# An audio tower on eight cores: weight splits cut into steps on three engines, a smaller first transfer, a ones column made on chip, and a new weave of the orders

## The chip, the cores and the metric

One Trainium2 chip, eight cores, the same program on each. The 32 batches are shared out, four to a core; the weights go to every core, but each core holds only the feed-forward expert that its batches use. Nothing passes between the cores. The metric is the device time of the slowest core in microseconds, the median of several runs.

## The reference, cut to what matters

Each batch of 375 x 64 passes five stages, here with their shapes.

```python
h = conv_token(x)                       # 9 taps, 64 -> 128 channels, 367 tokens; window norm, tanh, relu
h = h + attn0(layernorm(h))             # two 128->512->(256, 128) MLPs give keys/queries and embeddings; softmax
h = h + ffn0(layernorm(h))              # layernorm, 128x128, one expert 128->512->128 with gelu, 128x128, gelu
h = h + attn1(layernorm(h))             # 8 heads of 16, softmax over 367 tokens
h = h + moe(layernorm(h))               # router, top 2 of 8 experts 128->256->128 with gelu, weighted sum
...
    embs = jnp.einsum('bnh,dh->bnd', jax.nn.relu(jnp.einsum('bnd,hd->bnh', x, We1) + be1), We2) + be2
    kq = jnp.einsum('bnh,kh->bnk', jax.nn.relu(jnp.einsum('bnd,hd->bnh', x, Wk1) + bk1), Wk2) + bk2
```

Some products need more precision than one pass of TensorE's rounded format gives. For those the weight and the activation are each split into a rounded high part and the rest, and three products are added: high by high, high by low, low by high.

## The kernel before, in words

**Tiling.** A batch's 367 tokens stand as three chunks of 124 (`CH`, `TP`), 372 columns in all (`NT`). Two lanes (`ab_lanes`) of buffers hold two batches at a time: batches 0 and 2 in lane 0, 1 and 3 in lane 1; in the rows below a trailing `_0` or `_1` is the lane. Each lane has three banks of PSUM, `P`; the last stage has two, `PC`.

**Streams.** For each engine the work of a batch is three streams of named steps: `a` (convolution, first attention, first feed-forward), `b` (second attention), `c` (mixture of experts). `a0.hid0` is step `hid0` of stream `a` for batch 0. The table `ORDER` is written out, one list per engine, and `weave` issues the steps in that order; an engine runs them strictly in order, each after its semaphore waits. So a step that waits holds up everything behind it on its engine.

**Weight splits.** The weights to be split arrive in `WS` (1024 columns for the first attention, `k1` and `e1`; 1024 for `qk`; 2048 for `w1`) and, for the first feed-forward, in `FW` (512 columns). High parts go to `WH` and `F1H`, rests to `WL` and `F1L`. Before, ScalarE rounds the first 1024 columns in one instruction as the first thing it does (L1011, step `a0.split_hid`), VectorE subtracts them in one (L1192); GpSimd does both for the other three parts (L613, L615, L625, L627).

**The start.** SyncE issues the transfers in one queue: the two halves of batch 0's `x`, then the first 896 columns of `W` (convolution, identity, ones; 448 KB), small columns and rows, batch 1's `x`, then the rest. VectorE squares and sums the window of batch 0 (`E1t`, L502 to L505), TensorE adds over channels by a product with the ones column (L695), GpSimd takes the root (`power`, L589), ScalarE's tanh takes the scaled convolution (L1017), VectorE adds the bias and makes the layer norm's moments (L1199 and on), GpSimd their inverse root, VectorE the normalised `NA` (L1207), TensorE turns it (L713), and the hidden layers follow (`a.hid`, L679 to L681). GpSimd also presets three tiles for each lane with `b.presets`: `KZ`, `V` and `M` (L641 to L644).

**The second attention.** `b.qk` makes queries and keys; GpSimd finishes `Q` (L658, L661) and VectorE the keys `KZ` (L1332). 24 products of scores (L865) are each reduced to a maximum by VectorE (L1348); the maxima are turned (L874) and added into `Q` (L1359); then 24 transposed products (L904, steps `b.st`) go through ScalarE's exponential (L1110).

Of the kernel before, what the change touches and what calls it, by code (L numbers as in the profile page):

```python
# [82 lines left out]
W_FIRST, W_A, S_FIRST = W_AT["ones"][1], W_AT["next"][1], S_AT["e1"][1]  # L83
# [6 lines left out]
        b0.presets a0.window a0.root a1.window a1.root a0.rstd1 b1.presets a1.rstd1 a0.split_fc1 b0.split_qk  # L90
        c0.split_w1 a0.rstd2 a1.rstd2 b0.rstd1 b0.qk0 b1.rstd1 b0.qk1 b0.qk2 b0.qk3 b1.qk0 b1.qk1 b1.qk2
        b1.qk3 b0.rstd2 a2.window a2.root a2.rstd1 b1.rstd2 a3.window a3.root a3.rstd1 a2.rstd2 a3.rstd2
        b2.rstd1 b2.qk0 b3.rstd1 b2.qk1 b2.qk2 b2.qk3 b3.qk0 b3.qk1 b3.qk2 b3.qk3 b2.rstd2 b3.rstd2
    """.split(),
    "tensor": """
        a0.window a0.conv a0.conv/1 a0.conv/2 a1.window a1.conv a1.conv/1 a1.conv/2 a0.turn1 a0.hid0
        a0.hid0/e a0.hid1 a0.hid1/e a0.hid2 a0.hid2/e a0.hid3 a0.hid3/e a0.queries a0.queries/1 a0.queries/2
# [4 lines left out]
        a1.attend/2 a0.fc1_0 a0.fc1_1 a0.fc1_2 a0.fc1_3 a0.fc2 a0.fc2/1 a0.fc2/2 a0.fc2/3 a1.turn2 a0.last
        a1.attn a1.fc1_0 a1.fc1_1 a1.fc1_2 a1.fc1_3 a1.fc2 a1.fc2/1 a1.fc2/2 a1.fc2/3 b0.turn1 a1.last
        b0.qk0 b0.qk0/k b0.qk1 b0.qk1/k b0.qk2 b0.qk2/k b0.qk3 b0.qk3/k b0.values b1.turn1 b0.s0 b0.s0/1
        b0.s1 b0.s1/1 b0.s2 b0.s2/1 b0.s3 b0.s3/1 b0.s4 b0.s4/1 b0.s5 b0.s5/1 b0.s6 b0.s6/1 b1.qk0 b0.s7
# [1441 lines left out]
```

## Time and profile before

| what | value |
|---|---|
| runs, median (lowest to highest) | 369.58 us (367.91 to 369.83) |
| the profiled execution | 370.14 us |
| its span on the slowest core, 6 | 368.3 us |
| spans of the eight cores | 365.0 to 368.3 us, all at a granted clock of 0.94 to 0.95 |

The span runs from the first to the last instruction on one core; the 1.8 us between it and the execution's time lie around it. All rows are of core 6. Times in the rows are microseconds from the span's start. PE is TensorE, DVE is VectorE, ACT is ScalarE, POOL is GpSimd, SP is SyncE.

### The profile page before, as it was taken

To read this page: it belongs to the slowest core of one execution; us is meant where nothing else is said; L and a number is where in the kernel's file an instruction comes from. 1 tells how busy PE (TensorE), PEld (TensorE's weight loads), DVE (VectorE), ACT (ScalarE), POOL (GpSimd) and SP (SyncE) were. 2 spreads that over 40 slices of the span, in tenths; PEclk is the share of its full clock that TensorE was granted. 3 is DMA by queue.
4 is the path that set the end of the run, shared out by engine and by line. 5 is a ranking of instruction groups with operands and counts; after the bars stand their busy time and mean duration, and the time that the engine had idled before them with its cause. 6 is when DMAs were issued, how large, how long until landed. Compare 5 with 4: busy or idle time off the path is not lost.

```text
span 368.3 us, 5320 instructions; the slowest of 8 cores (365.0 to 368.3 us)
## 1 busy us (share of the span) xinstructions
PE 318.6 (86%) x1964; PEld 258.9 (70%) x1964; DVE 223.1 (61%) x637; ACT 185.2 (50%) x385; POOL 83.2 (23%) x106
## 2 busy tenths in 40 slices
...
DMA packets 3330, 7.57 MB, mean 21 GB/s; under 512 B 428, under 2 KB 2408, under 8 KB 3048
## 3 DMA queue, kind: packets, MB, share of 16 engines
...
## 4 chain that ended last, share of the span: by engine, by line
PE 50%; DVE 19%; issue 13%; ACT 8%; POOL 5%; DMA 2%; SPq 1%; DVEq 0%; POOLq 0%; ACTq 0%
PE P L740 5%; PE PC L991 5%; DVE KZ L1332 4%; DVE MX L1348 4%; PE P L865 3%; PE P L679 3%; PE P L991 3%; PE P L888 3%; PE P L680 3%; PE P L681 3%; PE P L750 3%; DVE HC L1437 2%; DMA WS<-in_split_w 2%; PE P L904 2%; PE P L809 2%
## 5 line engine op out<-in xcount | busy, mean ns | idle before, releaser
L1348 DVE TENSOR_REDUCE MX<-P 124x1 f32<-124x367 f32 x96 | 44.9, 530 | 4.3 <-PE P L865 4.1
L1110 ACT ACTIVATE ET<-P 124x372 f32<-124x372 f32 (+1 forms) x96 | 40.7, 492 | 13.3 <-PE P L904 11.7
L1139 ACT ACTIVATE G<-PC,C 128x372 f32<-128x372 f32 x48 | 27.1, 576 | 28.4 <-PE PC L681 27.9
L865 PE MATMUL P<-KZ,Q 128*124 128x372 f32 x96 | 33.8, 419 | 5.2 <-DVE V L1339 4.5
L991 PE MATMUL PC<-W,G 128*124 128x128 f32 x288 | 37.3, 274 | 0.9 <-ACT G L1139 0.9
L991 PEld LDWEIGHTS PC<-W,G 128*124 128x124 f32 x288 | 35.4, 186 | 1.8 <-ACT G L1139 1.2
L904 PE MATMUL P<-Q,KZ 128*124 128x372 f32 (+1 forms) x96 | 33.3, 397 | 2.5 <-ACT ET L1110 1.9
L589 POOL TENSOR_TENSOR smA<-smA,EXPO 124x3 f32<-124x3 f32 (+1 forms) x12 | 12.1, 1011 | 89.6 <-DVE smA L1256 62.0
L589 POOL TENSOR_TENSOR smB<-smB,EXPO 124x3 f32<-124x3 f32 x8 | 7.4, 929 | 108.0 <-DVE smB L1168 108.0
L865 PEld LDWEIGHTS P<-KZ,Q 128*124 128x124 f32 x96 | 19.8, 213 | 12.7 <-DVE MX L1348 6.0
L1090 ACT ACTIVATE QKR<-P,C 128x372 fp32r<-128x372 f32 x32 | 18.9, 590 | 17.5 <-PE P L681 14.1
L904 PEld LDWEIGHTS P<-Q,KZ 128*124 128x124 f32 (+1 forms) x96 | 17.3, 191 | 13.7 <-ACT ET L1110 10.4
L1437 DVE SCALAR_TENSOR_TENSOR HC<-PC,CB,HC 124x128 f32<-124x128 f32 x72 | 20.8, 344 | 7.4 <-PE PC L991 7.0
L1332 DVE SCALAR_TENSOR_TENSOR KZ<-QKR,C,QKF 64x372 fp32r<-64x372 f32 x32 | 24.4, 764 | 1.3 <-ACT QKF L1091 0.9
L679 PE MATMUL PC<-XHc,WH 128*128 128x372 f32 x48 | 19.2, 399 | 3.6 <-DVE HC L1437 2.0
L740 PE MATMUL P<-K,W 128*128 128x372 f32 x64 | 21.5, 479 | 0.3 <-ACT K L1027 0.3
L888 PE MATMUL P<-ET,V 124*32 124x372 f32 (+1 forms) x192 | 19.4, 525 | 0.9 <-ACT ET L1110 0.9
L1219 DVE SCALAR_TENSOR_TENSOR KQL<-P,C,KQH 128x372 fp32r<-128x372 f32 x8 | 4.8, 603 | 23.9 <-ACT KQH L1039 23.9
L1091 ACT ACTIVATE QKF<-P,C 128x372 f32<-128x372 f32 x32 | 18.9, 592 | 0.0
L661 POOL TENSOR_TENSOR Q<-QKR,QKF 128x372 fp32r<-128x372 f32 x16 | 16.9, 1054 | 1.3
L706 PE MATMUL P<-W,XX 128*124 128x128 f32 x120 | 17.0, 307 | 0.0
L740 PEld LDWEIGHTS P<-K,W 128*128 128x128 f32 x64 | 11.7, 190 | 6.8 <-ACT K L1027 0.9
...
## 6 DMA issues: line engine op xcount, KB each, us to landing
...
```

Source lines behind the costliest of these rows:

```text
L589: g.tensor_tensor(y, x, EXPO[0:TP, at:at + x.shape[1]], ALU.pow).then_inc(done.sem, 1)
L679: pe.matmul(o, wt[0], xt[0], start=True, stop=False)
L740: mm = pe.matmul(l.P[:, 2 * i, 0:NT], w("k2", 2 * j + i), l.K1[:, j, :], start=(j == 0), stop=(j == 3))
L865: pe.matmul(l.P[0:TP, (1 + u) % 3, 0:NT], chunk(l.Q[:, h // 2, :], c), l.KZ[:, h, :], start=True, stop=True).then_inc(l.s1_mm.sem, 1)
L888: mm = pe.matmul(l.P[32 * j:32 * j + 32, 0, 0:NT], l.V[0:keys(k), k, 4 * q + j, :], l.ET[0:keys(k), (4 * q + j) % ET_HEADS, k, :], start=( ...
L904: pe.matmul(l.P[0:keys(k), st_bank(i), 0:NT], chunk(l.KZ[:, h, :], k, keys(k)), l.Q2[:, h // 2, :], start=True, stop=True).then_inc(l.st_m ...
L991: mm = pe.matmul(tm((e + 1) % 2, k.PC)[:, c, :], chunk(k.G1[:, (2 * e + j) % 4, :], c), w("w2", 2 * e + j), start=(j == 0), stop=(j == 1))
L1110: s.activation(l.ET[0:rows, h % ET_HEADS, k, :], l.P[0:rows, st_bank(i), 0:NT], ACT.Exp, scale=FACTOR).then_inc(l.exp1.sem, 1)
L1139: s.activation(k.G1[:, t % 4, :], k.PC[:, bank, 0:NT], ACT.Gelu, bias=col("b1", t))\
L1332: last = v.scalar_tensor_tensor(out=l.KZ[r, 2 * p + i, :], in0=l.QKR[r, at + 1, :], scalar=col("kneg")[r, :], in1=l.QKF[r, at + 1, :], op0 ...
L1348: v.tensor_reduce(l.MX[:, u // CH, u % CH:u % CH + 1], l.P[0:TP, (1 + u) % 3, 0:L], AX.X, ALU.max)\
L1437: last = v.scalar_tensor_tensor(out=k.HC[:, c, :], in0=tm((e + 1) % 2, k.PC)[:, c, :], scalar=k.CB[:, c, e:e + 1], in1=k.HC[:, c, :], op0= ...
```

## The change

Five parts.

1. **Splits as a stream `s`.** ScalarE now makes all high parts, in six steps, and its first step is `a0.tanh` instead of a split. VectorE subtracts the first 1024 columns in two steps of 512, after `a0.scale1` and after `a0.turn1`. GpSimd subtracts the rest in seven pieces of 512 columns, spread through its list. TensorE waits for the pieces it needs.
2. **Transfers.** The first transfer of `W` holds the convolution alone (640 columns, 320 KB), the identity has one of its own, and no ones columns are sent.
3. **The ones column** is set on chip by GpSimd (`ONE`); a second new tile, `WARM`, is set to zero, and the function `warm` that would read it is not called.
4. **Presets in two steps**, `b.presets` (`KZ`) and `b.presets/1` (`V`, `M`); both `KZ` presets now come first on GpSimd.
5. **All four lists of `ORDER` are new.**

```diff
-W_FIRST, W_A, S_FIRST = W_AT["ones"][1], W_AT["next"][1], S_AT["e1"][1]
+W_CONV, W_FIRST, W_A, S_FIRST = W_AT["conv"][1], W_AT["ident"][1], W_AT["next"][1], S_AT["e1"][1]
...
-        a0.split_hid a0.tanh a0.turn1 a1.tanh a0.hid0 a0.hid0/e a0.hid1 a0.hid1/e a0.hid2 a0.hid2/e a0.hid3
+        a0.tanh s0.k1 a0.turn1 s0.e1 s0.fc1 a0.hid0 a0.hid0/e a0.hid1 a1.tanh a0.hid1/e a0.hid2 a0.hid2/e
...
-            sp.dma_start(W[:, 0:W_FIRST], weights[:, 0:W_FIRST]).then_inc(first_loaded.sem, 16)
+            sp.dma_start(W[:, 0:W_CONV], weights[:, 0:W_CONV]).then_inc(first_loaded.sem, 16)
+            sp.dma_start(W[:, W_CONV:W_FIRST], weights[:, W_CONV:W_FIRST]).then_inc(small_loaded.sem, 16)
...
+            def lower(lo, src, hi, ready):
+                g.wait_ge(hi_split.sem, ready)
+                g.tensor_tensor(lo, src, hi, ALU.subtract).then_inc(lo_split_g.sem, 1)
+
+            def pool_s(b):
+                yield "s.fc1"
+                lower(F1L[:, :], FW[:, 0:H0], F1H[:, :], 3)
+                for i in range(2):
+                    yield f"s.qk/{i}"
+                    r = slice(S_FIRST + i * 4 * D, S_FIRST + (i + 1) * 4 * D)
+                    lower(WL[:, r], WS[:, r], WH[:, r], 4)
+                for i in range(4):
+                    yield f"s.w1/{i}"
+                    r = slice(W1_AT + i * W1_PART, W1_AT + (i + 1) * W1_PART)
+                    lower(WL[:, r], WS[:, r], WH[:, r], hi_split.per)
...
-                    mm = pe.matmul(tm(0, l.P)[:, c, 0:1], chunk(l.S8, c), w("ones")[:, 0:1], start=True, stop=True)
+                    mm = pe.matmul(tm(0, l.P)[:, c, 0:1], chunk(l.S8, c), ONE[:, :], start=True, stop=True)
...
                 yield "a.conv"
+                if b == 0:
+                    pe.wait_ge(first_loaded.sem, 16)
...
+            def act_s(b):
+                half = S_FIRST // 2
+                yield "s.k1"
+                s.wait_ge(hid_loaded.sem, 16)
+                s.activation(WH[:, 0:half], WS[:, 0:half], ACT.Copy).then_inc(hi_split.sem, 1)
...
+                yield "s.fc1"
+                s.wait_ge(ffw_loaded.sem, 16)
+                s.activation(F1H[:, :], FW[:, 0:H0], ACT.Copy).then_inc(hi_split.sem, 1)
...
-            s.wait_ge(small_loaded.sem, 32)
-            run_streams(ORDER["scalar"], act_a, act_b, act_c)
+            s.wait_ge(consts_set.sem, 2)
+            run_streams(ORDER["scalar"], act_a, act_b, act_s, act_c)
...
+            def dve_s(b):
+                for i in range(2):
+                    yield f"s.hid/{i}"
+                    r = slice(i * 4 * D, (i + 1) * 4 * D)
+                    v.wait_ge(hi_split.sem, i + 1)
+                    v.tensor_tensor(WL[:, r], WS[:, r], WH[:, r], ALU.subtract).then_inc(lo_split_v.sem, 1)
```

**What stands in a row now.** In the order rows, a line number is that of the file the rows are from, and `x2` is two alike in a row. First ScalarE at the start of the program, before:

```order
L1011 ACT_TABLE_LOAD
L1011 ACTIVATE WH<-WS 128x1024
L1017 ACTIVATE TOK_0<-P_0,smA_0 124x128 x3
L1022 ACTIVATE XHa_0<-P_0 128x372
L1017 ACTIVATE TOK_1<-P_1,smA_1 124x128 x3
L1027 ACTIVATE K1_0<-P_0,C 128x372
L1033 ACTIVATE E1t_0<-P_0,C 128x372
```

and after:

```order
L1026 ACT_TABLE_LOAD
L1026 ACTIVATE TOK_0<-P_0,smA_0 124x128 x3
L1088 ACTIVATE WH<-WS 128x512
L1031 ACTIVATE XHa_0<-P_0 128x372
L1091 ACTIVATE WH<-WS 128x512
L1095 ACTIVATE F1H<-FW 128x512
L1038 ACTIVATE K1_0<-P_0,C 128x372
L1044 ACTIVATE E1t_0<-P_0,C 128x372
L1038 ACTIVATE K1_0<-P_0,C 128x372
L1026 ACTIVATE TOK_1<-P_1,smA_1 124x128 x3
```

The table load and the tanh of batch 0 come ahead of every split, the splits fall between the turns and the hidden layers, and the tanh of batch 1 moved behind three activations of batch 0's hidden layers. GpSimd from the first root on (`smA` is where roots go, L589 before and L598 after), before:

```order
L589 TENSOR_TENSOR smA_0<-smA_0,EXPO 124x3
L502 TENSOR_TENSOR E1t_1<-XX_1 128x382
L503 TENSOR_TENSOR E1t_1<-E1t_1 128x376
L504 TENSOR_TENSOR E1t_1<-E1t_1 128x372
L505 TENSOR_TENSOR E1t_1<-E1t_1 64x372
L589 TENSOR_TENSOR smA_1<-smA_1,EXPO 124x3
L589 TENSOR_TENSOR smA_0<-smA_0,EXPO 124x3
L641 MEMSET KZ_1 128x2976
L642 MEMSET V_1 124x24x15
L643 MEMSET V_1 124x24
L644 MEMSET M_1 124x1536
L589 TENSOR_TENSOR smA_1<-smA_1,EXPO 124x3
```

and after, where the two `KZ` presets stand ahead of these rows:

```order
L598 TENSOR_TENSOR smA_0<-smA_0,EXPO 124x3
L507 TENSOR_TENSOR E1t_1<-XX_1 128x382
L508 TENSOR_TENSOR E1t_1<-E1t_1 128x376
L509 TENSOR_TENSOR E1t_1<-E1t_1 128x372
L510 TENSOR_TENSOR E1t_1<-E1t_1 64x372
L598 TENSOR_TENSOR smA_0<-smA_0,EXPO 124x3
L624 TENSOR_TENSOR F1L<-FW,F1H 128x512
L598 TENSOR_TENSOR smA_1<-smA_1,EXPO 124x3 x2
L648 MEMSET V_0 124x24x15
L649 MEMSET V_0 124x24
L650 MEMSET M_0 124x1536
L624 TENSOR_TENSOR WL<-WS,WH 128x512 x2
```

Batch 0's inverse root no longer stands behind batch 1's root, and no preset follows it; a split of `FW` that waits for ScalarE stands between it and batch 1's root. VectorE in the second attention of batches 0 and 1, from the last keys of batch 0 on, before:

```order
L1339 TENSOR_TENSOR V_0<-P_0,ROW 124x24x16
L1348 TENSOR_REDUCE MX_0<-P_0 124x1 x11
L1321 TENSOR_TENSOR XLb_1<-P_1,XHb_1 128x372
L1348 TENSOR_REDUCE MX_0<-P_0 124x1 x11
L1332 SCALAR_TENSOR_TENSOR KZ_1<-QKR_1,C,QKF_1 64x372 x2
L1348 TENSOR_REDUCE MX_0<-P_0 124x1 x2
L1332 SCALAR_TENSOR_TENSOR KZ_1<-QKR_1,C,QKF_1 64x372 x2
L1354 TENSOR_SCALAR M_0<-MX_0 124x24
L1332 SCALAR_TENSOR_TENSOR KZ_1<-QKR_1,C,QKF_1 64x372 x2
L1359 TENSOR_TENSOR Q_0<-P_0,Q_0 128x372 x4
L1332 SCALAR_TENSOR_TENSOR KZ_1<-QKR_1,C,QKF_1 64x372 x2
```

and after:

```order
L1362 TENSOR_TENSOR XLb_1<-P_1,XHb_1 128x372
L1373 SCALAR_TENSOR_TENSOR KZ_0<-QKR_0,C,QKF_0 64x372 x2
L1380 TENSOR_TENSOR V_0<-P_0,ROW 124x24x16
L1389 TENSOR_REDUCE MX_0<-P_0 124x1 x24
L1373 SCALAR_TENSOR_TENSOR KZ_1<-QKR_1,C,QKF_1 64x372 x2
L1395 TENSOR_SCALAR M_0<-MX_0 124x24
L1373 SCALAR_TENSOR_TENSOR KZ_1<-QKR_1,C,QKF_1 64x372 x2
L1400 TENSOR_TENSOR Q_0<-P_0,Q_0 128x372 x4
L1373 SCALAR_TENSOR_TENSOR KZ_1<-QKR_1,C,QKF_1 64x372 x4
```

The 24 maxima of batch 0 now run in one piece, and two pairs of batch 1's keys instead of three come ahead of `Q_0`. Of the places that have no rows here, the prediction uses these, in step names: GpSimd's `a2.window` now comes ahead of `b0.rstd2`, `b1.qk0` ahead of `b0.qk2`, and `s0.w1/3` after `b0.qk3`; VectorE's `b0.turn1` comes ahead of `a1.last`, and `c1.e6` and `c1.e7` after `b3.maxT/3`; ScalarE's `c0.q2` and `c0.p3` come ahead of `a3.exp`, which puts two more table loads there (14 in the program, 12 before); TensorE's `c2.turn2` comes two score products earlier.

## Rows read from the trace of the kernel before

**Rows 1.** The page: busy time of each engine, and the chain that ended last

```profile
PE 318.6 (86%) x1964; PEld 258.9 (70%) x1964; DVE 223.1 (61%) x637; ACT 185.2 (50%) x385; POOL 83.2 (23%) x106
...
PE 50%; DVE 19%; issue 13%; ACT 8%; POOL 5%; DMA 2%; SPq 1%; DVEq 0%; POOLq 0%; ACTq 0%
```

**Rows 2.** Waits of TensorE: who waited <- for whom, us in total, times, longest

```profile
PE P L713 <- DVE NA L1207: 7.4, 1, 7.4
PE P L695 <- DMA W<-in_weights: 7.1, 1, 7.1
PE P L865 <- DVE V L1339: 4.5, 3, 3.2
...
PE P L695 <- POOL E1t L505: 1.9, 2, 1.5
...
PE P L679 <- DVE XLb L1321: 1.2, 1, 1.2
...
PE PC L679 <- DVE XLc L1399: 0.9, 1, 0.9
```

**Rows 3.** Timeline, 0 to 31 us: start, duration, engine, line, tiles, count, [idle before <-releaser]

```profile
5.58 0.54 DVE L505 TENSOR_TENSOR E1t<-E1t 64x372 f32<-64x372 f32 x1
...
8.36 6.25 PE L706 MATMUL P<-W,XX 128*124 128x128 f32 x30
...
13.65 1.28 ACT L1011 ACT_TABLE_LOAD   x1 [13.65 <-DMA WS<-in_split_w]
...
14.95 1.06 ACT L1011 ACTIVATE WH<-WS 128x1024 fp32r<-128x1024 f32 x1
...
15.91 0.86 ACT L1017 ACTIVATE TOK<-P,smA 124x128 f32<-124x128 f32 x3
16.04 1.23 DVE L1192 TENSOR_TENSOR WL<-WS,WH 128x1024 fp32r<-128x1024 f32 x1 [5.23 <-ACT WH L1011]
17.18 0.55 DVE L1199 TENSOR_TENSOR TOK<-TOK,ROW 124x384 f32<-124x384 f32 x1
...
19.61 1.69 POOL L589 TENSOR_TENSOR smA<-smA,EXPO 124x3 f32<-124x3 f32 x2 [6.00 <-DVE smA L1181]
21.24 2.58 POOL L641 MEMSET KZ<- 128x2976 f32 x1
21.33 4.59 DVE L1207 TENSOR_SCALAR NA<-HA,mvA,smA 124x128 f32<-124x128 f32 x3 [1.80 <-POOL smA L589]
...
25.98 0.88 PE L713 MATMUL P<-W,NA 124*128 124x124 f32 x3 [7.44 <-DVE NA L1207]
...
28.29 0.65 PE L679 MATMUL P<-XHa,WH 128*128 128x372 f32 x1 [1.42 <-DVE XLa L1214]
```

**Rows 4.** The same view at 74.74 us: three such instructions of VectorE

```profile
74.74 0.86 DVE L1262 TENSOR_SCALAR NA<-HA,mvA,smA 124x128 f32<-124x128 f32 x3 [1.44 <-POOL smA L589]
```

**Rows 5.** Windows of 4 us: busy PE, PEld, DVE, ACT, POOL (count); granted clock, DMA

```profile
28.00:32.00 4.00, 3.71 (x12) 3.75 (x13) 2.74 (x12) 1.84 (x4) 1.44 (x3) 0.50 0.01 4
...
100.00:104.00 4.00, 3.19 (x8) 2.03 (x8) 3.97 (x10) 0.00 (x0) 0.00 (x0) 0.50 0.00 0
```

**Rows 6.** Timeline, 94 to 125 us: maxima, keys, first exponentials of batch 0

```profile
100.68 4.99 DVE L1348 TENSOR_REDUCE MX<-P 124x1 f32<-124x367 f32 x11
...
111.97 1.92 DVE L1332 SCALAR_TENSOR_TENSOR KZ<-QKR,C,QKF 64x372 fp32r<-64x372 f32 x2
...
114.94 1.22 DVE L1332 SCALAR_TENSOR_TENSOR KZ<-QKR,C,QKF 64x372 fp32r<-64x372 f32 x2
...
116.29 1.85 DVE L1332 SCALAR_TENSOR_TENSOR KZ<-QKR,C,QKF 64x372 fp32r<-64x372 f32 x2
...
120.86 1.22 ACT L1110 ACTIVATE ET<-P 124x372 f32<-124x372 f32 x3 [1.37 <-PE P L904]
```

**Rows 7.** Timeline at 274 us, VectorE: one expert's sum into the result

```profile
274.33 0.87 DVE L1437 SCALAR_TENSOR_TENSOR HC<-PC,CB,HC 124x128 f32<-124x128 f32 x3
```

**Rows 8.** Timeline of ScalarE, 203 to 212 us: ahead of batch 3's first exponential

```profile
207.66 0.57 ACT L1045 ACTIVATE K<-P,smA 124x367 f32<-124x367 f32 x1 [4.24 <-DVE smA L1233]
```

More of the change, by code:

```diff
@@ L89 @@
     "gpsimd": """
[L90 to L93, printed above, removed]
+        b1.presets b0.presets a0.window a0.root a1.window a0.rstd1 s0.fc1 a1.root a1.rstd1 b0.presets/1
@@ L102 @@
[L102 to L105, printed above, removed]
-        b0.s7/1 b0.s8 b1.qk0/k b0.s8/1 b0.s9 b1.qk1 b0.s9/1 b0.s10 b1.qk1/k b0.s10/1 b1.qk2 b1.qk2/k b0.s11
@@ new lines @@
+        a2.conv/1 b1.st6/1 a2.conv/2 b1.st6/2 b1.st7 c0.turn2 b1.st7/1 b1.st7/2 c0.router b1.av1 b1.av1/1
+        b1.av1/2 b1.ctx a2.turn1 c0.first a2.hid0 a2.hid0/e a2.hid1 b1.ctxT a2.hid1/e a2.hid2 c0.combT
+        a2.hid2/e a2.hid3 b1.proj a2.hid3/e a2.queries a2.queries/1 a2.queries/2 a2.queries/3 c0.bias c0.p0
+        a2.keys a3.window a3.conv a3.conv/1 a3.conv/2 a2.keys/1 c0.e0 a2.keys/2 c0.e0/1 c0.e0/2 a2.keys/3
+        a2.emb c0.q0 a2.emb/1 a3.turn1 c0.p1 c0.e1 c0.e1/1 c0.e1/2 c0.q1 a3.hid0 a2.emb/2 a3.hid0/e a3.hid1
@@ new lines @@
+        c0.e7/1 c0.e7/2 a3.turn2 a2.fc1_2 a2.fc1_3 a2.fc2 a2.fc2/1 a2.fc2/2 c1.turn2 a2.fc2/3 a3.attn
+        c1.router a2.last a3.fc1_0 a3.fc1_1 a3.fc1_2 a3.fc1_3 a3.fc2 c1.first a3.fc2/1 a3.fc2/2 a3.fc2/3
+        c1.combT b2.turn1 a3.last c1.bias c1.p0 b2.qk0 c1.e0 c1.e0/1 c1.e0/2 c1.q0 b2.qk0/k b2.qk1 b2.qk1/k
+        c1.p1 c1.e1 c1.e1/1 c1.e1/2 c1.q1 b2.qk2 c1.p2 b2.qk2/k c1.e2 b3.turn1 c1.e2/1 c1.e2/2 c1.q2 b2.qk3
+        b2.qk3/k c1.p3 c1.e3 c1.e3/1 c1.e3/2 c1.q3 b2.values b2.s0 c1.p4 c1.e4 c1.e4/1 b2.s0/1 c1.e4/2 b2.s1
@@ new lines @@
+        a3.hid3 a3.hid3/e a2.exp a2.probsT a3.queries a3.keys a2.probsT/2 c0.q2 c0.p3 a3.exp c0.q3 a3.probsT
+        a3.probsT/2 c0.p4 c0.q4 a2.turn2 a2.turn2/1 c0.p5 c0.q5 c0.p6 c0.q6 a2.fc1_0 a2.fc1_1 a3.turn2
+        a2.fc1_2 a2.fc1_3 a3.turn2/1 c1.turn2 a2.gelu a3.fc1_0 a3.fc1_1 c1.top2 a3.fc1_2 a3.fc1_3 c1.first
+        b2.turn1 a3.gelu c1.p0 b2.qk0 c1.q0 b2.qk0/k b2.qk1 c1.p1 b2.qk1/k c1.q1 c1.p2 b2.qk2 b2.qk2/k
+        b3.turn1 c1.q2 b2.qk3 c1.p3 b2.qk3/k c1.q3 c1.p4 c1.q4 b3.qk0 b3.qk0/k b3.qk1 b3.qk1/k b3.qk2 c1.p5
@@ L189 @@
-        a2.scores/1 c0.e2 a2.scores/2 a3.queries a3.keys a2.probsT a2.recip a3.emb a3.scores a3.scores/1
-        a3.scores/2 a2.attend a2.moments2 c0.e3 a3.probsT a3.recip a2.scale2 c0.e4 a2.scale3 a3.attend
-        a3.moments2 c0.e5 a2.attn c0.e6 a3.scale2 a3.scale3 a2.fc2 c0.e7 a2.last a3.attn c1.router c1.x_low
-        a2.result b2.norm1 c1.top2 c1.rank c1.combT b2.scale1 a3.fc2 b2.bias c1.bias a3.last b2.turn1
-        a3.result c1.e0 b3.norm1 b2.qk0 c1.e1 b2.qk1 b3.scale1 b2.qk2 c1.e2 b2.qk3 b2.values b2.s0 b2.s0/1
```

282 lines of the change are left out of this document (142 added, 140 removed).

## The prediction

> **What bounds the kernel now.** I read the page first: TensorE is busy for 86% of the span, but only half of the chain that ended last is TensorE's; VectorE holds 19% [rows 1]. So the end is set by a busy TensorE with stalls in it, and the question is which stalls the change takes away. The waits of TensorE by releaser come next [rows 2]. The two longest, 7.4 and 7.1 us, both lie in the start. The third, 4.5 us in all on `V`, lies where the second attention of batches 0 and 1 begins. After that I read the timeline of the start [rows 3] and of that attention [rows 6], and the windows for busy shares and granted clock there [rows 5]. In the windows VectorE is busy 3.97 of 4 us at 100 us, so that stretch is VectorE's; TensorE's clock is at 0.50, its lower level of 1.2 GHz, both there and at 28 us.
>
> **The start, before.** The window sums are ready at 5.58 + 0.54 = 6.12, but TensorE starts only when the first `W` has landed, after 7.1 us [rows 2, 3]. The convolution of batch 0 ends at 8.36 + 6.25 = 14.61. ScalarE meanwhile waits for the split weights until 13.65, loads its table (1.28) and rounds 1024 columns, so the tanh starts at 15.91, and VectorE's bias waits behind its own 1.23 us split until 17.18. Then GpSimd runs two roots in a row, 1.69 us, where batch 0 needs the second. Last, the three instructions of `NA` take 4.59 us from 21.33 on, beside a `KZ` preset that started at 21.24 [rows 3]. Three such instructions take 0.86 us where no preset runs [rows 4].
>
> **The start, after, term by term.**
> - Ones on chip: TensorE can start at about 6.2, a gain of 0.9. The convolution waits for 320 instead of 448 KB; the window products cover that wait, since the whole 448 KB were there 0.9 us later. Convolution ends near 13.7. The separate identity is wanted only at the turn, some 6 us later, so I cost that transfer and its issue at nothing; if it were late, the turn would wait for it.
> - Tanh first: its table load now waits for the convolution and is on the path, so 13.7 + 0.05 + 1.28 = 15.0. That is 0.9 earlier than 15.91, no more: the old split hid the load.
> - Bias and moments start at 15.0 + 0.9 = 15.9 instead of 17.18, a total of 1.3; the half-size split of VectorE now comes after `NA`.
> - The inverse root runs alone, half of 1.69, so 0.8 more; total 2.1. The split of `FW` behind it on GpSimd waits for ScalarE, hence reads nothing while `NA` is made, and the presets have gone: `NA` at 0.86 instead of 4.59, 3.7 more. The turn starts near 25.98 - 5.8 = 20.2.
> - Turn to hidden layers took 28.29 - 25.98 = 2.3 us [rows 3]. Now the last third of batch 1's convolution stands between them, a third of some 3.5 to 6.25 us. At the high clock it fits into the 1.4 us that TensorE waited, at the low one it adds 0.7. Hidden layers start 5.1 to 5.8 us earlier.
> - Of 24 products in the hidden layers, 12 filled a 4 us window at the low clock [rows 5]. TensorE now rests some 4 us ahead of them, not 7.4, and the turn and the rest of the convolution fill it up to the first product; I give 0.5 for a clock that returns sooner (bounds 0 and 3).
> - Taken back: ScalarE's remaining splits (3 x 1024 columns at 1.06 each [rows 3], 3.2 us between `a0.hid3` and its last partner) lie beside 16 products of queries and keys; batch 1's root stands behind the split of `FW`, and its `NA` falls on the small presets. Nobody waits for batch 1 before the keys of batch 0 are half done. I charge 0.3 (0 to 1.5).
>
> Start in sum: 5.4 + 0.5 - 0.3 = **5.6 us** (4 to 8.5).
>
> **The second attention of batches 0 and 1.** `b0.turn1` ahead of `a1.last` on VectorE answers the 1.2 us wait for `XLb` [rows 2]; what is late next is the product of `a1.last` ahead of it, so 0.6 (0 to 0.9). Then VectorE is full. Before, three pairs of batch 1's keys, 1.92 + 1.22 + 1.85 = 4.99, came ahead of the last addition into `Q_0`; now two. The 1.22 pair is the bare price; the others ran beside GpSimd's own `Q`. With `b1.qk0` on GpSimd moved among the maxima, which take their 0.45 each (4.99 for 11), two pairs cost 2.44: 2.6 us less. `V_0` should come a little sooner, as GpSimd is idle beside `b0.qk3`, but `XLb_1` is put ahead of it: 0.4. First exponential at 120.86 before [rows 6], so 3.0 us earlier in relation (1 to 5). The late pair goes behind, where VectorE waits for products anyway. `s0.w1/3`, a subtraction of 512 columns on GpSimd, is placed beside maxima, which read PSUM; I cost it at nothing there, and at the 0.7 between 1.92 and 1.22 should it fall beside a key pair.
>
> **Other places.**
> - `a2.window` ahead of `b0.rstd2` on GpSimd: TensorE's longest wait there is 1.5 of 1.9 us [rows 2]. It should go; what comes late instead is `b0.scale2`, by three to four GpSimd steps, and batch 0's router behind it, which has other products ahead. 1.2 (0 to 1.5).
> - `c1.e6` and `c1.e7`, 0.87 each [rows 7], leave VectorE's full stretch of batches 2 and 3 and go to where it waits for TensorE. TensorE is nearly as full there: 0.9 of 1.74.
> - `c2.turn2` earlier answers the 0.9 us wait for `XLc` [rows 2]; the sums of batch 2's first expert come behind batch 3's norm, which takes part back: 0.5 (-1 to 1).
> - Two more table loads at `a3.exp`. ScalarE was idle for 4.24 us there [rows 8], and two loads of 1.28 with two activations of 0.57 need 3.7. I charge 0.3 (0 to 2.6).
>
> After a load the next instruction of ScalarE starts 14.95 - 13.65 = 1.30 us after the load did [rows 3], so a load costs its 1.28 us and no more. The Trainium skill, "ScalarE: Activation LUTs", section "What ACT_TABLE_LOAD costs", adds a drain of 1.38 us to each 1283 ns load, 2.66 us in total. By it the two loads and two activations would outgrow the idle 4.24 us by some 2.2 us, and the sum would be about 360; the row bears out the load's 1283 ns but not the drain.
>
> **Sum.** 5.6 + 0.6 + 3.0 + 1.2 + 0.9 + 0.5 - 0.3 = 11.5 us. The profiled execution took 370.14, of which 368.3 is the span; that becomes 358.6. It lies 0.56 above the median of the runs, 369.58, so I forecast **358 us**.
>
> **The rivals.**
> - *Only the start gains.* GpSimd now makes `b1.qk0` ahead of `b0.qk2`, and `b1.qk0` needs batch 1's low part, its products and ScalarE's copies first. Score products 13 and on of batch 0 wait for `b0.qk2`. That holds as long as it is ready within 12 maxima, 12 x 0.45 = 5.4 us, of the first; each us later is one lost. If it, or GpSimd beside the key pairs, takes the 3.0 back and the small terms cancel: 369.6 - 5.6 = 364. For it: one lane now waits on the other. Against: VectorE had no work from batch 1 in that stretch that it lacks now.
> - *The two table loads are not covered.* Batch 3's attention is late by them: 358.1 + 2.6 - 0.3 = 360.4.
> - *The clock stays up.* The hidden layers and the maxima ran at 0.50 [rows 5]. Without a long rest of TensorE, up to 3 us come from the hidden layers and as much from the second attention: 352. Against: the rest of some 4 us ahead of the turn remains.
> - *Slower: the clock stays down through the second attention.* Running 24 maxima in one piece leaves TensorE's products thinly spread, and a clock at 0.50, as at 100 us [rows 5], may last into the exponentials and the second maxima, where TensorE has most to do. Every us of work at the lower level costs one more. It decides from 11.5 + 1.9 = 13.4 us of work that ran at the upper level before; then 372. Against: the clock recovered before within the same stretch.
> - *It does nothing*: hidden layers wait for weights or splits in the new steps as long as for `NA` before, 369. Against: the steps ahead of them add up to under 3 us of ScalarE and VectorE, and the transfer had landed at 13.65.
>
> **How the numbers follow.** About 0.5%, 1.85 us, is what a measurement of this kernel can tell from no change. Chances: forecast 0.50, table loads 0.08, start alone 0.20, clock up 0.13, nothing 0.04, slower 0.05. The forecast's own terms spread it from 353 to 362. To leave no more than 2 in 10 out, the range takes in the start alone and reaches the clock case: 352 to 365. Faster by over 0.5%: 0.50 + 0.08 + 0.20 + 0.13 = 0.91; within: 0.04; slower: 0.05.
>
> **What would show it.** Right: first window products near 6.2; tanh at 15.0 with its load just ahead; `NA` of batch 0 under 1 us long and starting near 19.3; hidden layers at 22.5 to 23.2; 24 maxima in one piece of some 11 us; the first exponential of batch 0 at about 111 to 112; TensorE's waits for `NA`, for `W` and for the window sums of batch 2 gone or halved. Wrong: a long wait of TensorE for a split, of ScalarE for GpSimd at `b0.qk2`, idle TensorE ahead of batch 3's probabilities, or a granted clock of 0.50 over more than the stretches it covers now.

## The result, and the profile after

The changed kernel takes 352.58 us (median; 352.08 to 353.65), the kernel before beside it 368.99. The ratio is 0.9546, with a 95% interval of 0.9527 to 0.9565: 16.4 us faster, where 11.5 were forecast. The profiled execution of the changed kernel took 353.65 us, its span is 351.9. Where times below come from several chips, ratios to the kernel before on the same chip are compared. Ratios, mean spans and times at 0.50 leave out executions in which one die ran longer at a lower clock; the medians take them in, which matters for experiment 2 alone (363.04, where the two executions left took 358.55 and 362.60).

The page of the changed kernel, busy time and chain, against [rows 1]:

```profile
PE 314.6 (89%) x1964; PEld 253.9 (72%) x1964; DVE 212.7 (60%) x638; ACT 189.1 (54%) x392; POOL 77.3 (22%) x106
...
PE 64%; DVE 21%; ACT 8%; POOL 2%; issue 2%; DMA 1%; SPq 0%; DVEq 0%; ACTq 0%
```

TensorE's share of the chain has gone from 50 to 64%. Its waits, against [rows 2] (us in total, times, longest):

```profile
PE P L698 <- DVE E1t L510: 7.0, 1, 7.0
PE P L720 <- DVE NA L1240: 4.2, 2, 3.8
...
PE P L682 <- DVE XLb L1362: 1.2, 2, 0.7
...
PE PC L682 <- DVE XLc L1440: 0.6, 1, 0.6
...
PE P L878 <- DVE V L1380: 0.4, 1, 0.4
```

The first wait is as long as before: 7.0 for the window sums instead of 7.1 for the weights. The one for `NA` is 3.8 instead of 7.4 at its longest, the one for `V` 0.4 instead of 4.5, and the one for the window sums of batch 2 is gone.

The start on the timeline of the slowest core (start, duration, engine, line, tiles, count, [idle before <-releaser]), against [rows 3]:

```profile
6.96 1.37 PE L698 MATMUL P<-ONE,E1t 128*124 128x1 f32 x6 [6.96 <-DVE E1t L510]
...
14.07 1.28 ACT L1026 ACT_TABLE_LOAD   x1 [14.07 <-PE P L711]
...
15.36 0.88 ACT L1026 ACTIVATE TOK<-P,smA 124x128 f32<-124x128 f32 x3
...
19.63 0.86 DVE L1240 TENSOR_SCALAR NA<-HA,mvA,smA 124x128 f32<-124x128 f32 x3 [0.98 <-POOL smA L598]
...
20.64 0.85 PE L720 MATMUL P<-W,NA 124*128 124x124 f32 x3 [3.81 <-DVE NA L1240]
...
23.27 0.66 PE L682 MATMUL P<-XHa,WH 128*128 128x372 f32 x1
```

And the second attention of batches 0 and 1, against [rows 6]:

```profile
94.15 6.33 DVE L1389 TENSOR_REDUCE MX<-P 124x1 f32<-124x367 f32 x14
101.15 4.55 DVE L1389 TENSOR_REDUCE MX<-P 124x1 f32<-124x367 f32 x10 [0.67 <-PE P L878]
...
112.23 5.73 ACT L1147 ACTIVATE ET<-P 124x372 f32<-124x372 f32 x15
```

The 24 maxima take 11.55 us (94.15 to 105.70), and the first exponential of batch 0 comes at 112.23 instead of 120.86.

**The cores now differ.** Before, the spans of the eight cores lay between 365.0 and 368.3 us in the profiled execution. After (span and mean granted clock of TensorE):

```profile
core 0: 349.2 us, clock 0.973
core 1: 344.6 us, clock 0.992
...
core 3: 347.3 us, clock 0.982
...
core 5: 351.9 us, clock 0.965
```

The mean clock tells how long a core was at the lower level, 0.50 or 1.2 GHz: 2 x (1 - clock) x span. Over all 32 core spans of the changed kernel's runs, a straight line gives 342.1 us plus 0.37 for each us at 0.50 (correlation 0.97). The mean time at 0.50 is 13.3 us, before it was 37.3. A run lasts as long as its slowest core, so both numbers stand in the tables below: the time, and the mean span of the eight cores, which a single core's chance moves less.

**Where the time came from.** The same marks on ScalarE (first activation of the hidden layers, first copy of `b0.qk0`, first exponential, first gelu of c0, c1 and c2) and VectorE's last instruction, mean of the eight cores of each profiled execution, cut the span into stages. The forecast's terms stand beside them, that of `c2.turn2` in the row in which the wait lay that it answers (0.9 us for `XLc` just ahead of c2's first gelu); the four runs between take the order of the kernel before from a cut on (experiments 1 to 4).

| Stage, us | before | old order from b0.qk0 | from c0 | from c1 | from c2 | after | gain | forecast |
|---|---|---|---|---|---|---|---|---|
| start to hidden layers | 29.2 | 23.3 | 23.5 | 23.8 | 23.6 | 24.0 | 5.2 | 5.6 |
| to b0.qk0 | 57.6 | 56.9 | 56.5 | 56.7 | 56.8 | 56.9 | 0.7 | 0.6 |
| to first exponential | 32.2 | 32.2 | 29.1 | 28.9 | 29.2 | 29.1 | 3.1 | 3.0 |
| to first gelu of c0 | 41.3 | 41.0 | 39.9 | 39.9 | 40.1 | 39.9 | 1.4 | 1.2 |
| to first gelu of c1 | 74.5 | 74.5 | 73.3 | 71.7 | 71.7 | 71.7 | 2.8 | -0.3 |
| to first gelu of c2 | 77.8 | 77.8 | 78.0 | 75.9 | 72.4 | 72.5 | 5.3 | 1.4 |
| to VectorE's last | 49.7 | 49.7 | 50.4 | 50.1 | 47.6 | 47.8 | 1.9 | 0.0 |

By this table the first four stages came out within 0.4 us of their terms, and the last three, forecast at 1.1 together, gained 10.0.

The rows from c0 on need care, for the marks are ScalarE's, and TensorE has not done the same products by each of them in both orders. In the new order the 33 products of `b1.av1`, `b1.ctx` and `a2.turn1` stand ahead of `c0.first`, in the old one behind it; they take TensorE 3.4 us after, all of it ahead of c0's first gelu, where before only 0.3 lay. By c1's first gelu it has also done 2.5 us more of batch 3's feed-forward (means of the cores). So the row of c0 hides about 3.1 us of gain beside its 1.4, and the row of c1 shows work that moved out. The two together, from the first exponential to c1's first gelu, went from 115.8 to 111.6 with 2.5 us more work done: some 6.7 us, where 0.9 was forecast. That leaves some 2.8 for the row of c2 and the 1.9 of the last.

Of the 20.4 us of the mean core, the slowest core kept 17.8 (VectorE's last instruction at 363.7 before, at 345.9 after), and its span 16.4: after VectorE's last instruction the span goes on for 6.0 us on that core, before for 4.6. There the last stores of c2 and c3 now come closer together, 1.3 us apart instead of 1.8. Before, then after:

```profile
361.90 0.26 SPq L557 DMA_DIRECT2D out<-HC  x1
...
363.70 0.26 SPq L557 DMA_DIRECT2D out<-HC  x1
```

```profile
344.56 0.26 SPq L565 DMA_DIRECT2D out<-HC  x1
344.86 0.94 SPq L567 DMA_DIRECT2D out<-HC  x1
...
345.88 0.37 SPq L565 DMA_DIRECT2D out<-HC  x1
```

### The profile page after: what moved, and what is told of

Read it like the earlier page. It is cut to its first block, busy times and chain, and to the rows that moved or that the text cites. A ratio compares the mean times of both kernels' runs of the same rounds, so it can differ in the third digit from the quotient of the medians.

```text
span 351.9 us, 5344 instructions; the slowest of 8 cores (344.6 to 351.9 us)
## 1 busy us (share of the span) xinstructions
PE 314.6 (89%) x1964; PEld 253.9 (72%) x1964; DVE 212.7 (60%) x638; ACT 189.1 (54%) x392; POOL 77.3 (22%) x106
## 4 chain that ended last, share of the span: by engine, by line
PE 64%; DVE 21%; ACT 8%; POOL 2%; issue 2%; DMA 1%; SPq 0%; DVEq 0%; ACTq 0%
PE PC L1005 7%; PE P L917 5%; PE P L901 5%; PE P L751 5%; DVE MX L1389 4%; PE P L878 4%; PE P L711 4%; PE P L682 4%; PE P L684 4%; PE P L683 4%; ACT ET L1147 3%; PE P L1005 3%; DVE KZ L1373 3%; PE P L761 2%; PE PC L682 2%
## 5 line engine op out<-in xcount | busy, mean ns | idle before, releaser
L1147 ACT ACTIVATE ET<-P 124x372 f32<-124x372 f32 (+1 forms) x96 | 39.5, 506 | 9.6 <-PE P L917 8.7
L598 POOL TENSOR_TENSOR smA<-smA,EXPO 124x3 f32<-124x3 f32 (+1 forms) x12 | 12.2, 1014 | 84.9 <-DVE smA L1289 60.4
L917 PEld LDWEIGHTS P<-Q,KZ 128*124 128x124 f32 (+1 forms) x96 | 17.0, 185 | 16.4 <-ACT ET L1147 9.6
L878 PEld LDWEIGHTS P<-KZ,Q 128*124 128x124 f32 x96 | 18.0, 192 | 10.9 <-DVE MX L1389 9.8
L598 POOL TENSOR_TENSOR smB<-smB,EXPO 124x3 f32<-124x3 f32 x8 | 7.1, 891 | 69.9 <-DVE smB L1207 69.9
L1373 DVE SCALAR_TENSOR_TENSOR KZ<-QKR,C,QKF 64x372 fp32r<-64x372 f32 x32 | 20.7, 647 | 1.1 <-ACT QKF L1128 0.7
L682 PE MATMUL PC<-XHc,WH 128*128 128x372 f32 x48 | 19.1, 397 | 2.0 <-DVE HC L1478 1.4
L901 PE MATMUL P<-ET,V 124*32 124x372 f32 (+1 forms) x192 | 18.6, 516 | 1.2 <-ACT ET L1147 1.2
L711 PE MATMUL P<-W,XX 128*124 128x128 f32 x120 | 17.9, 314 | 0.0
L711 PEld LDWEIGHTS P<-W,XX 128*124 128x124 f32 x120 | 17.2, 226 | 0.0
L684 PE MATMUL PC<-XHc,WL 128*128 128x372 f32 x48 | 16.4, 341 | 0.0
L662 POOL TENSOR_TENSOR Q<-QKR,QKF 128x372 fp32r<-128x372 f32 x16 | 16.0, 1003 | 1.3
## 6 DMA issues: line engine op xcount, KB each, us to landing
W<-in_weights SPq DMA_DIRECT2D x1, 1280.0 KB, 19.1
```

Of the source, the lines that this page charges most:

```text
L682: pe.matmul(o, wt[0], xt[0], start=True, stop=False)
L684: return pe.matmul(o, wt[1], xt[0], start=False, stop=True)
L711: mm = pe.matmul(tm(1, l.P)[:, c, :], l.XX[:, c * TP + 2 * j:c * TP + 2 * j + TP], w("conv", j), start=(j == 0), stop=(j == NPAIR - 1))
L878: pe.matmul(l.P[0:TP, (1 + u) % 3, 0:NT], chunk(l.Q[:, h // 2, :], c), l.KZ[:, h, :], start=True, stop=True).then_inc(l.s1_mm.sem, 1)
L901: mm = pe.matmul(l.P[32 * j:32 * j + 32, 0, 0:NT], l.V[0:keys(k), k, 4 * q + j, :], l.ET[0:keys(k), (4 * q + j) % ET_HEADS, k, :], start=( ...
L917: pe.matmul(l.P[0:keys(k), st_bank(i), 0:NT], chunk(l.KZ[:, h, :], k, keys(k)), l.Q2[:, h // 2, :], start=True, stop=True).then_inc(l.st_m ...
```

## The experiments

All but the last two alter the changed kernel in one respect. Mean span and mean time at 0.50 are over a kernel's runs.

| Run | us | ratio to before (95%) | mean span | at 0.50 |
|---|---|---|---|---|
| before | 369.96 (mean) | | 366.0 | 37.3 |
| changed kernel | 352.58 | 0.9546 (0.9527 to 0.9565) | 346.9 | 13.3 |
| 1 old order from b0.qk0 | 364.42 | 0.9839 (0.9816 to 0.9861) | 360.6 | 28.7 |
| 2 old order from c0 | 363.04 | 0.9739 (0.9659 to 0.9820) | 355.9 | 19.1 |
| 3 old order from c1 | 356.33 | 0.9624 (0.9594 to 0.9655) | 351.3 | 14.5 |
| 4 old order from c2 | 351.46 | 0.9478 (0.9442 to 0.9513) | 345.8 | 11.0 |
| 5 KZ preset beside NA | 353.05 | 0.9543 (0.9508 to 0.9579) | 349.2 | 15.6 |
| 6 all presets beside NA | 356.25 | 0.9636 (0.9598 to 0.9674) | 352.6 | 22.0 |
| 7 tanh's table early | 350.05 | 0.9460 (0.9438 to 0.9483) | 345.9 | 13.4 |
| 8 fillers | 349.61 | 0.9459 (0.9418 to 0.9499) | 346.2 | 9.2 |
| 9 first transfer old | 351.36 | 0.9509 (0.9470 to 0.9548) | 347.3 | 12.4 |
| 10 c1 parts early | 353.28 | 0.9560 (0.9519 to 0.9600) | 348.2 | 12.4 |
| 11 table and fillers | 349.00 | 0.9447 (0.9414 to 0.9481) | 345.7 | 9.4 |
| 12 the same, old order from c2 | 347.74 | 0.9407 (0.9376 to 0.9438) | 344.7 | 8.6 |

**Experiments 1 to 4: the order of the kernel before, from a cut on.** Each engine's list is put together by this rule (for run 1 the cut is `b0.qk0` on all four engines, with `s0.w1/3` behind `b1.qk0`; the others cut at `c0.first`, `c1.first`, `c2.first` of TensorE and the steps that belong to them on the other engines):

```diff
+head = AFTER[e][:AFTER[e].index(cut[e])]
-ORDER[e] = AFTER[e]
+ORDER[e] = head + [s for s in BEFORE[e] if s not in head]
```

> The changed kernel's new first stage, with the order of the kernel before from the first projection of the second attention (b0.qk0) on, on all engines. Every theory takes the start for about 6 us (forecast 5.6 and 0.6), so 363 (361.5 to 364.5). Where the rest of the 16.4 us lies is the dispute. Sum as forecast: 4.2 in the second attention, 0.4 in the first expert stage, 0.9 in the third stage (c1 beside b2 and b3). Theory C (clock): what the forecast lacks, some 5 us, lies in the second attention, where TensorE's granted clock was 0.50 for 15 to 18 us of the kernel before and for 3 to 6 us of the changed one. Theory O (order): it lies in the stage of c1, b2 and b3, from the first gelu of c1 to that of c2, which took 77.9 us before (core 6) and 72.7 us after (core 5) at a clock of 0.99 and 0.97.

> New order through the second attention of b0 and b1, order of the kernel before from the first expert stage (c0.first) on. Sum as forecast: 4.2 faster than the run with the old order from b0.qk0 on, 358.6. Theory C (clock): 8 to 9 faster than it, about 354. Theory O (order): 3.5 to 4.5 faster, 358 to 360.

> New order through the first expert stage and the features of a2 and a3, order of the kernel before from c1.first on. Sum as forecast: 358.9, as the run before it or 0.3 slower (two more table loads are in this stretch). Theory C (clock): about 354, no more than 1 from the run before it. Theory O (order): about 357.5 (the stage was 1.5 us shorter in the traces), and the last 5 us still missing.

> New order through the stage of c1, b2 and b3, order of the kernel before from c2.first on. Sum as forecast: 0.9 faster than the run with the old order from c1 on, 358.0. Theory C (clock): as the run before it, about 353.5. Theory O (order): 4 to 5 faster than the run before it, 352.5 to 353.5; what is left to the changed kernel (352.6) is under 1 us.

The ratios, times the 370 us of before, give: start 6.0 us, second attention 3.7 (the interval of run 2 is 6 us wide), first expert stage 4.3, stage of c1, b2 and b3 5.4, last stage -2.5, each uncertain by some 1.5 or more. The mean spans say 5.4, 4.7, 4.5, 5.5 and -1.1, and the profiled executions of the table agree within some 1.5. Theory C, that the missing 5 us lie in the second attention, falls: there the sum's 4.2 was near. Theory O holds for its stage. But for the first expert stage the sum had a small loss and theory O 1.5 us, and none had a loss in the last stage.

The first expert stage's 4.5 us are not all a gain over the kernel before, for run 2 is a mixture of two orders. In it `c0.combT` comes right behind `c0.first`, and TensorE waits 2.1 us for `CB` on every core, which it does in neither kernel:

```profile
PE PC L976 <- DVE CB L1457: 2.1, 1, 2.1
```

So run 2 puts the second attention's gain too low and the first expert stage's too high. The last stage of the table grew 2.5 us shorter in run 4, with its own order unchanged. Its first products, batch 3's value products, take TensorE 3.4 us behind the mark in run 3 and 1.6 in run 4, and most of that difference goes with the clock: in run 3 it is at 0.50 for 3 to 7 us between 292 and 303 us on every core; in run 4 five cores show nothing of that there, and three some 3 us. So this piece hangs on what went before it.

What the stage of c1, b2 and b3 waited for, on core 1, first before, then after (window: its length, busy time of PE, PEld, DVE, ACT, POOL, granted clock, DMA share and GB/s; then TensorE's waits in it):

```profile
233.20:311.00 77.80, 72.14 (x456) 54.60 (x460) 60.84 (x159) 52.01 (x114) 18.08 (x27) 1.00 0.01 4
...
PE P L904 <- ACT ET L1110: 1.3, 4, 0.5
PE PC L679 <- DVE HC L1437: 1.1, 2, 0.7
...
PE P L874 <- DVE Q L1359: 0.7, 1, 0.7
PE P L809 <- ACT K L1066: 0.6, 1, 0.6
```

```profile
219.70:292.00 72.30, 70.01 (x457) 54.04 (x460) 57.81 (x153) 50.40 (x112) 16.06 (x26) 1.00 0.01 4
...
PE P L917 <- ACT ET L1147: 0.9, 3, 0.5
PE P L887 <- DVE Q L1400: 0.5, 1, 0.5
```

The clock is at its upper level in both. TensorE was busy for 72.14 of 77.80 us: the stage belongs to TensorE, and its 5.66 idle us were twelve waits, none over 0.9 us and 5.5 together, the 0.9 for `XLc` of [rows 2] among them. After, 2.29 are idle. The other 2.1 us are TensorE's own work, less by what moved across the marks, most of it batch 3's feed-forward that now stands ahead of the first; run 3, which has that shift and the old order behind it, is 2.1 shorter than run 2 there.

**Experiments 5 and 6: the presets of batch 1 beside `NA` again.**

```diff
-b1.presets b0.presets a0.window a0.root a1.window a0.rstd1 s0.fc1
+b0.presets a0.window a0.root a1.window a0.rstd1 b1.presets s0.fc1
```

For run 6 `b1.presets/1` follows `b1.presets`.

> The changed kernel with one step moved on GpSimd: the zeros of KZ of batch 1 come behind a0.rstd1 again, as in the kernel before, where VectorE's NA of batch 0 took 4.59 us beside them. Forecast term: 3.7 us lost, 352.6 + 3.7 = 356.3. Theory C (clock) adds to that: TensorE rests 3.7 longer ahead of batch 0's first turn, so more cores spend more time at 0.50 in the first 35 us; in the changed kernel's runs a core's span grew by 0.37 us for each us at 0.50, and 3 to 7 us more make 1.1 to 2.6: 357.4 to 358.9. Rival: the head is not on the path that sets the end, 352.6.

> The changed kernel with all presets of batch 1 (KZ, V and M) behind a0.rstd1 on GpSimd, as in the kernel before; with KZ's alone there, NA took 2.89 us, beside the 2.58 of the presets, and the mean span of the eight cores grew by 2.3 while the slowest core's, and the time, did not. If NA waits out whatever GpSimd writes beside it, it takes 4.5 to 4.7 here, as in the kernel before (4.59). Forecast term: 3.7 us on the path, 356.3. Theory C (clock, slowest of eight): the mean span grows by 3.7 to 5 (350.6 to 352), the time by less, since the clock now falls at the same place on all cores instead of on some: 354 to 357. Rival (GpSimd's presets don't hold NA up; a transfer did): NA 0.9 to 2.9, 352.6.

The timeline of run 5, then of run 6:

```profile
20.35 2.58 POOL L642 MEMSET KZ<- 128x2976 f32 x1
20.43 2.89 DVE L1237 TENSOR_SCALAR NA<-HA,mvA,smA 124x128 f32<-124x128 f32 x3 [0.98 <-POOL smA L595]
```

```profile
19.97 2.58 POOL L642 MEMSET KZ<- 128x2976 f32 x1
20.06 4.60 DVE L1237 TENSOR_SCALAR NA<-HA,mvA,smA 124x128 f32<-124x128 f32 x3 [0.99 <-POOL smA L595]
22.49 0.40 POOL L645 MEMSET V<- 124x360 f32 x1
22.83 0.14 POOL L646 MEMSET V<- 124x24 f32 x1
22.88 1.38 POOL L647 MEMSET M<- 124x1536 f32 x1
```

`NA` ends 0.4 us after GpSimd's last preset in both: 23.32 after 22.93, 24.66 after 24.26. It waits the presets out, one or four. In run 6 the time is 3.7 us longer (3.3 by the ratios), as the forecast's term says. The mean span grew by 5.7, though, with 8.7 us more at 0.50; so the clock added to it on the mean core, as theory C has it, and the agreement of the time is in part chance. In run 5 `NA` loses 2.0 and the mean span 2.3, yet the time does not move: the cores that were fast in the changed kernel lose it, the slowest do not (the mean over the runs of the slowest span is 351.05 against 350.55). So run 5 has the rival's number, but not for its reason: the head is on the path of the mean core, and run 6 shows it in the time. Theory C, which asked for more time than the sum in run 5, missed there.

**Experiment 7: tanh's table loaded at ScalarE's start.**

```diff
             s.wait_ge(consts_set.sem, 2)
+            warm(ACT.Tanh)
             run_streams(ORDER["scalar"], act_a, act_b, act_s, act_c)
```

> The changed kernel with one tanh of a zero column at ScalarE's start, so that the function's table is loaded while the first transfers run. In the profile of the changed kernel the load (1.28 us at 14.07) ends at 15.36, when the tanh of batch 0 starts. Forecast's reading (the load lies on the path): 1.3 faster, 351.3 (350.5 to 352). Rival (the path goes another way, by the weights' halves or by NA beside a transfer): 352.6.

The timeline of its slowest core:

```profile
0.72 1.28 ACT L1105 ACT_TABLE_LOAD   x1 [0.72 <-PEq L1576]
...
7.64 6.36 PE L708 MATMUL P<-W,XX 128*124 128x128 f32 x30
...
14.04 0.88 ACT L1023 ACTIVATE TOK<-P,smA 124x128 f32<-124x128 f32 x3 [11.82 <-PE P L708]
```

The tanh follows the convolution directly. The mean span falls by 1.0, near the 1.3 of the load; the time falls by 2.5, as the slowest core also improved (mean of the slowest span 347.7 against 350.55). The load was on the path, as the forecast had it.

**Experiment 8: fillers in TensorE's waits.**

```diff
+            def fill(n):
+                for i in range(n):
+                    pe.matmul(PC[:, 0, 0:D], w("conv", 0), w("conv", 1), start=True, stop=True)
...
                 yield "a.turn1"
                 if b == 0:
+                    fill(9)
...
                 yield "a.turn2"
+                if b < 2:
+                    fill(4 if b == 0 else 2)
...
                 yield "b.turn1"
+                if b == 1:
+                    fill(4)
```

> The changed kernel with 19 matmuls more, 128 by 128 on the conv weights into a bank that nothing reads, in four of TensorE's waits: 9 ahead of a0.turn1, 4 ahead of a0.turn2, 2 ahead of a1.turn2, 4 ahead of b1.turn1 (0.31 us each, 5.9 us in waits of 3.8, 1.6, 0.9 and 1.7 us). Theory C (the clock falls because TensorE rests there): the stretches at 0.50 from 18 to 26, at 58 to 62 and from 86 to 92 shrink or go, 7 to 14 us on the slowest cores, at 0.37 us each 2.6 to 5: 347.5 to 350. Sum as forecast (only waits count): the fillers lie in waits, 352.6, up to 354 where they outlast one.

The kernel does more work and is 3.0 us faster; the intervals of the two ratios do not meet. In the changed kernel's profile TensorE is at 0.50 from 18 to 26 us, from 60 to 64 and from 86 to 94 on some or most cores. These stretches are gone on all eight. In their place every core has one that begins between 92 and 102, some 3 us long on five, 10 on two, and two of 3 on one, and the mean time at 0.50 falls by 4.1, not by the 7 to 14 expected on the slowest. The mean span falls by only 0.7. What the fillers bring is mostly the slowest core: its span is 347.9 in the mean of the runs, 350.55 without them. That TensorE's rests ahead of the first two stretches let its clock fall is shown by this. The third only came later, so its cause stays open.

**Experiment 9: the first transfer whole again.**

```diff
-            sp.dma_start(W[:, 0:W_CONV], weights[:, 0:W_CONV]).then_inc(first_loaded.sem, 16)
-            sp.dma_start(W[:, W_CONV:W_FIRST], weights[:, W_CONV:W_FIRST]).then_inc(small_loaded.sem, 16)
+            sp.dma_start(W[:, 0:W_FIRST], weights[:, 0:W_FIRST]).then_inc(first_loaded.sem, 16)
...
-            pe.wait_ge(consts_set.sem, 1)
+            pe.wait_ge(first_loaded.sem, 16)
```

> The changed kernel with the first weight transfer whole again (conv, ident and a block of ones, from which the window's ones column is taken), and TensorE waiting for it ahead of its first product. Forecast term: 0.9 us lost at the start, 353.5. Rival: the window of batch 0 (E1t at 6.82 in the profile after) comes later than the transfer anyway, so nothing is lost: 352.6.

The ones column is read from that transfer again. The time is 351.36 and the intervals overlap, so the time loses nothing that can be told from no change. The rows do lose something. In the mean of the cores TensorE's first product comes 0.73 us behind the window sums, against 0.15 in the changed kernel and 0.95 before, and on most cores it waits for the transfer (core 7):

```profile
8.12 1.19 PE L694 MATMUL P<-W,E1t 128*124 128x1 f32 x5 [8.12 <-DMA W<-in_weights]
```

The hidden layers start 0.5 us later, and the mean span is 0.4 longer. So the rival's time holds, but its reason, that the window sums come later than the transfer, holds on few cores.

**Experiment 10: the last parts of c1 among the maxima again**, each of the two where the kernel before has it:

```diff
-b3.qk2 b2.maxT b3.qk3 b2.maxT/0
+b3.qk2 b2.maxT b3.qk3 c1.e6 b2.maxT/0
...
-b3.s0 b3.s0/1 b3.s1 b3.s1/1
+b3.s0 b3.s0/1 b3.s1 c1.e7 b3.s1/1
...
-b3.maxT/3 c1.e6 c1.e7 b2.ctx
+b3.maxT/3 b2.ctx
```

> The changed kernel with two steps moved on VectorE: the last two expert parts of c1 (c1.e6, c1.e7) stand among the maxima of b3 again, as in the kernel before, and not behind them. Forecast term: 0.9 lost in the stage of c1, b2 and b3, 353.5. Theory O (that stage's 5 us come from many small waits of TensorE, not from this pair): 352.6 to 353.5, with the stage from the first gelu of c1 to that of c2 within 1 us of the changed kernel's 72.3 on a core whose clock stays up. Rival (the pair carries the stage's gain): 356 to 358.

The stage is 73.5 instead of 72.5 us long in the mean of the cores, the mean span grows by 1.3, the time by 0.7, which is within the intervals. The forecast's 0.9 for this pair was a fair price for it; the rest of the stage's gain lies in the other moves, as theory O has it.

**Experiments 11 and 12: put together.** Run 11 has tanh's table early and the fillers (7, 4, 2, 4, and 2 ahead of `b1.qk0`), run 12 also the order of the kernel before from c2 on.

> The changed kernel with tanh's table loaded at ScalarE's start (alone 350.05) and with fillers (19 of them alone gave 349.61), now 7 ahead of a0.turn1, 4 ahead of a0.turn2, 2 ahead of a1.turn2, 4 ahead of b1.turn1 and 2 ahead of b1.qk0. If the two gains are apart, the mean span of the cores falls by 1.0 and 0.7 to 345.2 and the time to 347 (346 to 348.5). If both only take away the worst core's stretches at 0.50, the gain is had once: 349 to 350.

> The run before it with the order of the kernel before from c2.first on, which alone gave 351.46 against 352.58 (intervals of the two ratios overlap). If that order is better for the last 50 us: 345.5 to 346.5, 1 less than the run before it. If the difference was the clock's chance: as the run before it.

349.00: the two gains are had once, not twice; either takes away the worst core. With the old last stage it is 347.74, ratio 0.9407, the fastest version here, 1.4% ahead of the changed kernel. The interval of run 12 overlaps that of run 11, but run 4 differs from the changed kernel by the same 1 us of mean span. The intervals of run 4 and the changed kernel do not meet (the expectation says that they do). From VectorE's last instruction to the end of the span it is 4.3 us in run 12 and 5.4 in run 11, mean of the cores, and the last stores of c2 and c3 are 1.8 us apart in run 12 and 1.3 in run 11. That the spacing is what shortens the end was not tested by itself. The spans of run 12 lie close together again:

```profile
core 2: 345.9 us, clock 0.983
...
core 5: 343.5 us, clock 0.988
```

## Why the prediction was right and wrong

**The whole.** The time lies in the range, but at its fast edge: the sum with its bounds ended at 353, and the range went to 352 only to reach a rival whose gain was placed elsewhere. So that it holds the result is luck. The steps that missed stand below.

**The start** (5.6 us forecast, 5.2 in the mean of the cores, and 5.0 on the slowest, 23.27 instead of 28.29) was right in sum, but not in every row. *Ones on chip* was right in its gain and wrong in its row: 6.2 was forecast for the first product, 6.96 measured. The forecast took the window sums at 6.12 from core 6, whose input had landed by 3.83 us; over the cores VectorE's first window instruction starts between 3.80 and 4.48 before, between 4.04 and 4.59 after. But the time from the window sums to the first product fell from 0.95 to 0.15 us in the mean of the cores, 0.8 where 0.9 was forecast. Run 9 gives 0.6 of that back, and shows it in the mean span (0.4) and not in the time. *Tanh first* was right on the load's place (run 7) and late on its row (15.36 against 15.0, as the convolution ended at 13.99 instead of 13.7). *`NA`* at 0.86 us was right to the row, and its 3.7 us are found again in the time of run 6; the cause, a preset beside it, is shown by runs 5 and 6. *Hidden layers* at 23.27 lie just behind 22.5 to 23.2. The 0.6 of `b0.turn1` is on the row (batch 0's wait for `XLb` went from 1.19 to 0.49 us). The *clock term* of 0.5 and the *charge* of 0.3 fall with it into the stage to `b0.qk0`, which gained 0.7; the runs don't tell them apart.

**The second attention** was right up to its first exponential: 3.1 us in relation against 3.0, first exponential at 112.23, just behind 111 to 112, maxima of 11.55 against 11, two key pairs of 1.21 ahead of `Q_0`. TensorE's time at 0.50 in that stage also fell, from 14.9 to 3.8 us in the mean, but VectorE is busy there for 30.0 of 32.2 us before and 27.6 of 29.1 after. The key pairs were not undone by themselves.

**From there to c1's first gelu** is the step that failed most: 1.2 for `a2.window` less 0.3 for the table loads, 0.9 in sum, and some 6.7 measured. The 1.4 that the table has for the stage to c0's first gelu agrees with 1.2 by luck, as 3.1 us of work moved into it. The wait that the term of `a2.window` answers is gone (1.48 us on every core before). The rest was put at nothing: that `b1.av1`, `b1.ctx` and `a2.turn1` come ahead of `c0.first` is in no term. TensorE's waits in the two stages fell from 6.2 to 4.0 us in the mean, and its time at 0.50 there from 6.4 us to none. That the clock makes up what the waits leave was only argued; no run holds it apart from the order.

**The table loads** cost no time that shows: TensorE waits for a gelu for 0.2 us in their stage in run 3, which has both loads, and for 0.4 before. The Trainium skill, "ScalarE: Activation LUTs", section "What ACT_TABLE_LOAD costs", with its drain of 1.38 us behind each load, would have the tanh start 2.66 us after the load began; it starts 15.36 - 14.07 = 1.29 us after. Here, as before the change, the trace bears out the load and not the drain.

**The stage of c1, b2 and b3** failed next. The forecast went to it with VectorE's rows, because VectorE was full there, and priced one pair of instructions at 0.9 and one wait, for `XLc`, at 0.5. The table has 5.3, some 2.8 without the work that moved ahead of it, and the mean spans of runs 3 and 4 have 5.5 for its order. In the mean of the cores TensorE's waits in it fell from 5.5 to 1.9 us, though its time at 0.50 there rose from 0.6 to 2.5. TensorE was the busier of the two (72.14 of 77.80 us against 60.84), and its idle time was a sum of a dozen short waits, none over 0.9 us; a list of waits headed by those of 7 us does not show them. The new order more than halves them, 5.66 us idle to 2.29; the wait for `XLc` ahead of c2's first gelu is gone. Which of its moves does the rest is open, apart from the pair of run 10.

**The last stage.** The table's 1.9 us, forecast at nothing, go with the clock: TensorE's time at 0.50 in the stage fell from 3.2 to 0.5 us in the mean, and batch 3's value products at its start from 3.5 to 2.1. That the clock is their cause was only argued; run 4 has as much with the old order in the stage itself. Run 4 keeps `c2.turn2` where the new order has it, so the term of 0.5 is not undone there. What it undoes is the order from `c2.first` on, in which the sums of batch 2's first expert come behind batch 3's norm. The forecast counted that as a part taken back; it costs about 1 us, at the last stores.

**The rivals.** The time lies on the number of *the clock stays up*, 352, but that case put its gain in the hidden layers and the second attention, which brought what the sum had by then. Time at 0.50 did fall from 37.3 to 13.3 us in the mean; at 0.37 each it would be worth 8.9, an estimate that is too high for the stretch around 100 us, where VectorE is full and a slower TensorE costs little. *Only the start gains* and *slower* are out by runs 1 and 2.
